# Weight rounding, rank passes and sort columns of a graph layer in another order, with five of 18 one-hots on ScalarE

**Profile.** One profiled execution on the slowest core, in us unless ns is written; L12 is line 12 of the kernel. 1 busy time (PEld: TensorE's weight loads), 2 busy tenths in 40 slices (PEclk: granted clock), 3 DMA queues, 4 the chain that ended last, 5 costly groups with the idle time before them and its releaser, 6 DMA issues.

```text
span 1297.1 us, 19374 instructions
## 1 busy us (share of the span) xinstructions
PE 1035.4 (80%) x4675; PEld 678.3 (52%) x4676; DVE 638.8 (49%) x1728; ACT 628.2 (48%) x1378; POOL 547.9 (42%) x426
## 2 busy tenths in 40 slices
PE   5989999876666878899997666331999988999980
PEld 4767777633332434444543333211877867787760
DVE  6979777989983111123344556850333232233324
ACT  5744555589986665787778886110111111111100
POOL 2000000000003777777777775264743498365006
PEclk9989999978986999999999999575999998999995
DMA  7462322100006777777776776405351591542007
GB/s 240 170 235 110 138 97 88 74 17 8 17 17 253 211 212 210 212 211 212 210 209 199 210 206 171 154 19 220 139 195 40 194 336 37 195 166 75 33 27 235
DMA packets 75175, 194.62 MB, mean 150 GB/s; under 512 B 9774, under 2 KB 10158, under 8 KB 75092
## 3 DMA queue, kind: packets, MB, share of 16 engines
q0 software_dynamic: 29984, 99.39, 25.6%
q1 hardware_dynamic: 36788, 79.03, 17.2%
q10 hardware_dynamic: 8320, 15.21, 3.3%
HBM read 150.79 MB, written 42.81 MB: 149 GB/s over the span
## 4 chain that ended last, share of the span: by engine, by line
PE 60%; DVE 14%; DMA 9%; issue 6%; POOL 5%; ACT 3%; POOLq 2%; SPq 0%; DVEq 0%; ACTq 0%
PE pair L830 7%; PE pair L832 7%; PE pair L831 7%; PE bank L830 7%; PE bank L832 6%; PE bank L831 6%; DMA work<-h_table,gidx 6%; PE pair L955 4%; DVE work L1342 4%; DVE work L1340 4%; PE pair L956 4%; PE bank L1098 2%; ACT work L719 2%; POOLq L567 2%; POOL work L571 1%
## 5 line engine op out<-in xcount | busy, mean ns | idle before, releaser
L571 POOL DMA_INDIRECT work<-h_table,gidx x313 | 296.1, 946 | 454.9 <-DVE gidx L1362 353.3
L955 PE MATMUL pair<-work 128*128 x392 | 154.0, 393 | 71.8 <-SPq L470 26.4
L801 ACT ACTIVATE hT_hi<-bank 128x512 fp32r<-128x512 f32 x54 | 32.3, 599 | 273.4 <-PE bank L1098 273.4
L717 ACT ACTIVATE dist<-iota_f,ndst 128x128 f32<-128x128 f32 x392 | 153.3, 391 | 22.8 <-PE pair L957 11.5
L719 ACT ACTIVATE work<-dist,ones 128x128 f16<-128x128 f32 x392 | 157.4, 401 | 12.7
L956 PE MATMUL pair<-work 128*128 x392 | 152.6, 389 | 0.0
L584 POOL TENSOR_TENSOR weights<-w_raw,weights 128x4096 fp32r<-128x4096 f32 x16 | 144.0, 9001 | 1.3
L1373 DVE TENSOR_SCALAR count_f<-pair,w_scale 128x1 f32<-128x1 f32 x80 | 17.5, 218 | 252.9 <-PE pair L957 252.8
L955 PEld LDWEIGHTS pair<-work 128*128 128x128 f16 x392 | 38.2, 97 | 175.2 <-issue 166.0
L581 POOL TENSOR_SCALAR weights<-w_raw 128x4096 fp32r<-128x4096 f32 x16 | 58.3, 3645 | 142.2 <-DMA w_raw<-in_w 111.6
L875 PE MATMUL bank<-work 128*128 128x392 bf16 x313 | 74.5, 385 | 48.6 <-DVE work L1342 47.0
(11 more groups left out here) (266 smaller groups left out, 2119.5 us busy)
## 6 DMA issues: line engine op xcount, KB each, us to landing
w_raw<-in_w SPq DMA_DIRECT2D x16, 2048.0 KB, 11.2
h_table<-stage SPq DMA_DIRECT2D x80, 256.0 KB, 2.0
wrel_raw<-in_w_rel_t SPq DMA_DIRECT2D x7, 1024.0 KB, 11.4
x_slots<-work POOLq DMA_DIRECT2D x1, 6912.0 KB, 27.0
xs<-x_slots ACTq DMA_DIRECT2D x27, 256.0 KB, 2.9
y_slots<-y_sb ACTq DMA_DIRECT2D x27, 256.0 KB, 2.0
work<-h_table,gidx POOLq DMA_INDIRECT x313, 3.7
b_row<-in_b SPq DMA_DIRECT2D x8, 512.0 KB, 4.5
```

The source lines that it names most:

```text
L571: g.indirect_dma_start(msg[:, slot, :], None, h_table, bass.IndirectOffsetOnAxis(ap=gidx[:, t:t + 1], axis=0)).then_inc(gathered[slot], 16)
L717: s.activation(dist[:, t % 2, :], iota_f[:, 1:P + 1], ACT.Square, bias=ndst[:, t:t + 1]).then_inc(dist_ready, 1)
L955: mm(agg[:, one, :], hot, msg[:, bass.ds(slot, 1), 0:D], start=False, stop=False, skip_group_check=True)
```

**Timings so far.**

- time, median of 3 runs: 1301.66 us (1298.19 to 1303.2)
- time of the profiled execution: 1298.93 us
- its span in the trace: 1297.1 us
- busy share PE, DVE, ACT, POOL: 80%, 49%, 48%, 42%
- chain that ended last, by engine: PE 60%, DVE 14%, DMA 9%, issue 6%, POOL 5%, ACT 3%
- DVE, 80 to 400 us: idle for ACT's weights: 23.6 us

**Task.**

```python
xn = _layernorm(x)
out = jnp.einsum('ni,oi->no', xn, W_self)
h_rel = jnp.einsum('ni,roi->rno', xn, W_rel)
msg = h_rel[edge_type, src]
seg = edge_type * N + dst
agg = segment_sum(msg, seg, R * N).reshape(R, N, d_out)
cnt = jnp.maximum(segment_sum(1, seg, R * N), 1.0)
out = out + jnp.sum(agg / cnt, axis=0) + bias
x = x + out + mix(xn)          # attention without softmax
x = x + ffn(_layernorm(x))     # top-2 of 8 experts
```

**Change tried.** Four things change at once. `W_AT`, the tile of a type at which ScalarE rounds the next type's weights (the squares are taken one tile before, and summed over partitions one tile after), goes from 4 to 1 for all types but the first. `TYPE_AFTER`, the pairs of rank passes ahead of which VectorE does a type's rest and scale, goes from 7, 14, 21, 28, 36 to 6, 15, 24, 33, and the last type is done behind the ranks, ahead of the first column. The columns are spread behind tiles 62 to 79 (17 or 18 behind each) instead of 72 to 79. Of three batches ScalarE builds two, two and one of the step one-hots, five of 18 instead of six; VectorE builds the others.

```diff
-    ACT_COLS = 2
+    ACT_COLS = (2, 2, 1)
...
-    W_AT = 4
-    COLUMNS_FROM = 72
+    W_AT = (4,) + (1,) * (R - 1)
+    COLUMNS_FROM = 62
...
+        def act_cols(batch):
+            return min(ACT_COLS[batch % 3], EC - batch * COLS)
+
+        def act_cols_before(batch):
+            return batch // 3 * sum(ACT_COLS) + sum(ACT_COLS[:batch % 3])
...
-                at_least(act, step_hot_ready, batch * ACT_COLS)
-                cs = range(min(ACT_COLS, EC - batch * COLS))
+                at_least(act, step_hot_ready, act_cols_before(batch))
+                cs = range(act_cols(batch))
...
-                    act.wait_ge(step_dist_ready, batch * ACT_COLS + c + 1)
+                    act.wait_ge(step_dist_ready, act_cols_before(batch) + c + 1)
...
-                if t == W_AT - 1 and r + 1 < R:
+                if t == W_AT[r] - 1 and r + 1 < R:
                     square(r + 1)
-                if t == W_AT and r + 1 < R:
+                if t == W_AT[r] and r + 1 < R:
                     round_type(r + 1, slice(0, KD))
...
-                    pe.wait_ge(step_hot_ready, batch * ACT_COLS + min(ACT_COLS, EC - batch * COLS))
+                    pe.wait_ge(step_hot_ready, act_cols_before(batch) + act_cols(batch))
...
-                if n % NT == W_AT + 1 and n // NT + 1 < R:
+                if n % NT == W_AT[n // NT] + 1 and n // NT + 1 < R:
                     sum_squares(n // NT + 1)
...
-            TYPE_AFTER = {7: 3, 14: 4, 21: 5, 28: 6, 36: 7}
+            TYPE_AFTER = {6: 3, 15: 4, 24: 5, 33: 6}
             for i in range(NB // 2):
                 if i in TYPE_AFTER:
                     next_type(TYPE_AFTER[i])
...
             dve.wait_ge(steps_set, 1)
+            next_type(R - 1)
...
-                for j in columns[ACT_COLS:]:
+                for j in columns[act_cols(batch):]:
```

**Predicted.** VectorE was taken to pace the stretch up to the last column, with what follows only shifting. -26 + 5.5 + 19 gave about -2 us, taken as -5 for a less loaded ScalarE: 1296 us, range 1285 to 1306.

**Effect.** Slower: a run takes 0.97% more time than it did.

The changed kernel takes 1313.71 us (median of 4 runs, 1311.83 to 1317.28) where the kernel before takes 1302.33 us (4 runs, 1298.19 to 1303.2): ratio 1.0097, 95% interval 1.0082 to 1.0113. It is slower by about 1%, and the time lies above the predicted range.

The account below looks back on a forecast made before the run.

Parts of the forecast that it names:

- The earlier start: At VectorE's first column: waits for weights and squares nearly all go, columns begin 26 us earlier, near 226 instead of 252.
- waits at cut batches: In VectorE's column stretch: 16 of 17 tiles cut a batch, about 31 us idle instead of 12.3, 19 us more.
- With ScalarE less loaded the waits should be shorter: At VectorE's stalls in the columns: rather shorter stalls, so the sum of about -2 us was taken as -5.
- The moved one-hots: In the columns: ScalarE leaves 18 one-hots to VectorE, 0.31 us each, 5.5 us given back.
- The rival case: At the cut tiles: each stalls VectorE 3.4 us, 54 us in all, time about 1317 us; chance of slower 0.15.

**Why the prediction was wrong.**

The prediction was 1296 us, made of a start of the columns 26 us earlier, 5.5 us more work for VectorE, 19 us more waiting at the h tiles that interrupt the columns, and some 3 us off for a less loaded ScalarE. The measured time was 1313.71 us against 1302.33. The main cause: VectorE waited 30.0 us more, not 19, for ring slots held by batches that an h tile had cut in two, and that is more than the 23.8 us by which its columns began earlier.

- **The earlier start: right, 2 us short.** VectorE's first column came at 228.64 instead of 252.45 us, 23.8 us earlier, since its waits for rounded weights and squares fell from 27.9 to 3.9 us. That this is worth nothing by itself also held: with only the type work moved, VectorE waited 24.47 us for TensorE to come through tile 72, and the time was 1299.49 us.
- **The main cause: waits at cut batches, right in kind and mis-sized.** VectorE fills a ring of two batches of six columns. When an h tile comes while TensorE has used only a part of a batch, the batch's slots stay taken until the tile is through and the rest of the columns used; VectorE can fill one more batch and then stands. With 17 or 18 columns behind each of 18 tiles, 16 batches were cut, and VectorE stood 42.3 us instead of 12.3. The step that failed is the price of a cut: 31 us were reckoned for 16 cuts (about 1.9 us each), and they took 2.64 us each. With whole batches of six behind each tile, and nothing else changed, the waits fell to 8.9 us and the time to 1276.92 us, 36.8 us less. That shows the cause: the same 18 tiles, uncut, leave nearly all of the gain.
- **Why the price was too low: it was read at the cheapest cut.** The estimate took it from one gap of the kernel before, at 346.46 us. These are all the seven waits that made up its 12.3 us (start, duration, work of VectorE, in brackets the wait before it and what ended it, a column's matmul on TensorE):

```profile
275.96 1.26 DVE L1340 TENSOR_SCALAR work<-iota_h,typ_i,dloc_f 128x392 bf16<-128x392 f16 x4 [3.37 <-PE bank L875]
293.80 1.26 DVE L1340 TENSOR_SCALAR work<-iota_h,typ_i,dloc_f 128x392 bf16<-128x392 f16 x4 [0.21 <-PE bank L875]
311.31 1.26 DVE L1340 TENSOR_SCALAR work<-iota_h,typ_i,dloc_f 128x392 bf16<-128x392 f16 x4 [2.38 <-PE bank L875]
329.58 1.26 DVE L1340 TENSOR_SCALAR work<-iota_h,typ_i,dloc_f 128x392 bf16<-128x392 f16 x4 [0.64 <-PE bank L875]
346.46 1.26 DVE L1340 TENSOR_SCALAR work<-iota_h,typ_i,dloc_f 128x392 bf16<-128x392 f16 x4 [1.76 <-PE bank L875]
365.91 1.26 DVE L1340 TENSOR_SCALAR work<-iota_h,typ_i,dloc_f 128x392 bf16<-128x392 f16 x4 [1.82 <-PE bank L875]
383.18 1.26 DVE L1340 TENSOR_SCALAR work<-iota_h,typ_i,dloc_f 128x392 bf16<-128x392 f16 x4 [2.14 <-PE bank L875]
```

The tiles came after 39, 78, 117, 156, 195, 234 and 273 columns. Of these 78, 156 and 234 are whole batches of six, so the second, fourth and sixth wait are of uncut tiles (2.67 us in all) and the other four are of cuts: 9.65 us, 2.41 us each. At that price 16 cuts take 38.6 us (an estimate from these rows), and the forecast's own sum comes to about 1308 us before the 3 us for ScalarE, slower than before.

- **What makes cuts differ: TensorE's clock, in both kernels.** The tile of the 1.76 us gap ran at full clock, with a matmul every 0.23 us; the three dearer cuts of the kernel before lay where the granted clock was 0.73 (271 to 276 us), 0.69 (299 to 310 us) and 0.66 (375 to 380 us). In the changed kernel seven cuts took 1.44 to 1.75 us and eight 2.73 to 4.45 us, the longest at a tile mostly at the lower level (granted clock 0.54, a matmul every 0.43 us). Had all 16 been of 1.55 us, the waits would have been 25 us and the time some 17 us lower (an estimate from these rows). The Trainium skill, "TensorE: Matmul & The Clock Gate", Part 1, gives the clock two levels, 1.2 and 2.4 GHz. At these, 512 columns take 0.43 and 0.21 us (an estimate from that page's clocks); the trace's 0.43 us agrees, and its 0.23 us is a little longer.
- **"With ScalarE less loaded the waits should be shorter": wrong.** What VectorE waits for at a cut is TensorE's last column of the cut batch (the profile names that matmul at all 16 waits), and a less loaded ScalarE does not bring it sooner. With the moved one-hots on ScalarE again the waits were 41.8 us, practically the same.
- **The moved one-hots: right in the trace, larger in the time.** VectorE's stretch grew by 35.8 us, of which 30.0 are waits and 5.0 the moved one-hots, 17 (not the 18 reckoned with) of 0.29 us. But undoing them alone brought 1303.95 us, some 9 us less by the ratios, and with the columns behind tiles 72 to 79 they cost 4.4 us. Of the 9 us about 4 are not explained; the profiled execution with the one-hots back had six long waits instead of eight, but that is one execution each. With whole batches the one-hots on ScalarE again brought nothing (1278.25 us), and TensorE then waited 20.0 us for ScalarE. They are the second loss, not the first: undone alone, they leave the kernel 0.3% slower than before, where whole batches make it 1.8% faster.

The sum by the trace: -23.8 (start) + 30.0 (waits at cuts) + 5.0 (one-hots) = +11.2; measured at the end of the columns +12.0, and in the time +11.4 us. Against the forecast of about -5 us, 11 us are the cuts, 2 us the start, and 3 us the relief from ScalarE that did not come. The rival case, in which each cut was as long as the longest seen before (3.4 us), stood at 1317 us and came closer. That is in part luck: the cuts took 2.64 us each, and the rival's own terms add up to about 1323 us (-26, +5.5, and 54 instead of 12.3 us of waits).

The Trainium skill, "Perfetto Trace Analysis", Optimization Strategy, says that a gap which repeats on the engine that should be saturated can mean too little buffer for the next tile. The trace agrees that slots were what VectorE waited for; here the same two batches of buffer were nearly enough (8.9 us of waits) once no tile cut a batch.

**What to carry to other kernels.**

Where one engine fills a ring in batches and another consumes it between other work, put the other work on the boundaries of the batches: a batch cut in the middle holds its slots for the whole interruption (1.4 to 4.5 us a cut here, 1.9 us or less without). Before interleaving more finely, count the cuts, put each wait of the trace down to the interruption that it belongs to, and price a cut by all of them, those at the lower clock too, not by one gap. And an earlier start upstream may be worth nothing until the consumer comes earlier as well: here the earlier ranks alone gave 0.2% and whole batches alone 0.3%, and both together with the columns behind more tiles 1.8%.

**What was not expected of the hardware.**

The granted clock of TensorE in this stretch changed from tile to tile, in both kernels: 0.74 over 270 to 290 us and 0.91 over 310 to 330 us in the kernel before, 0.87 over 300 to 400 us in the changed one. A lower clock lengthened the waits at cuts, but the cuts do not by themselves bring it: with the cuts left and the one-hots on ScalarE again it was 1.00 over 310 to 330 us, and with whole batches 0.83 over 270 to 290 us and 1.00 over 310 to 370 us. In the changed kernel TensorE waited 1.70 and 1.63 us for columns ahead of the tile at 257 us, which ran at full clock, and just as long ahead of the tile at 267 us, most of which ran at the lower level. What makes the level fall here was not tried by itself and stays open.
